# Cached keys and values: one gather of 4 KB rows of four keys per step, with the mask in their order

**Trace summary.** How to read it: one execution, slowest core, us unless ns; L and a number is a source line. 1 busy time by engine, 2 the same in 40 slices (tenths; PEclk the granted TensorE clock), 3 DMA queues, 4 the chain that set the end, 5 groups by cost and what they waited for, 6 DMA issues and landing times.

```text
span 1190.3 us, 19890 instructions
## 1 busy us (share of the span) xinstructions
PE 1157.3 (97%) x6864; PEld 1015.2 (85%) x6864; DVE 931.2 (78%) x2294; ACT 758.3 (64%) x2017; POOL 886.9 (75%) x957
## 2 busy tenths in 40 slices
PE   7789999999999999999999999999999999999997
PEld 4568888888888888888888888888888888888886
DVE  6678778878778878787788787887787877887875
ACT  3356657756667666666677566676666756775763
POOL 6677778777787778877787777877778777877751
PEclk9799999999999999999999999999999999999999
DMA  5232112210122011121021101220112210011100
GB/s 198 84 115 82 36 32 76 66 42 23 32 89 66 25 37 40 68 71 36 28 80 49 59 20 36 89 63 27 37 30 77 72 36 26 29 36 54 37 28 27
DMA packets 19770, 64.20 MB, mean 54 GB/s; under 512 B 5203, under 2 KB 5459, under 8 KB 17622
## 3 DMA queue, kind: packets, MB, share of 16 engines
q0 software_dynamic: 12800, 34.10, 9.7%
q1 hardware_dynamic: 6726, 28.58, 6.6%
q10 hardware_dynamic: 144, 0.26, 0.1%
HBM read 60.82 MB, written 2.10 MB: 53 GB/s over the span
## 4 chain that ended last, share of the span: by engine, by line
PE 78%; POOL 13%; DVE 4%; issue 2%; DMA 1%; ACT 1%; POOLq 0%; SPq 0%; DVEq 0%; ACTq 0%
PE ps_s L406 10%; PE ps_r L260 10%; PE ps_r L261 10%; PE ps_r L262 10%; PE ps_o L260 6%; PE ps_o L261 6%; PE ps_o L262 6%; PE ps_s L261 5%; PE ps_s L262 5%; PE ps_s L260 5%; POOL prob L902 4%; POOL kv_raw L884 3%; PE ps_r L368 2%; PE ps_r L375 2%; POOL wqkv_lo L924 2%
## 5 line engine op out<-in xcount | busy, mean ns | idle before, releaser
L902 POOL TENSOR_SCALAR prob<-prob,inv_sum 128x640 f32<-128x640 f32 x256 | 247.9, 974 | 147.8 <-DVE inv_sum L791 147.8
L780 DVE CUSTOM_DVE_ANT_0 prob<-ps_s,mask 128x640 f32<-128x640 f32 x256 | 209.6, 819 | 172.9 <-PE ps_s L262 172.9
L884 POOL DMA_INDIRECT kv_raw<-kv,idx x256 | 259.3, 1013 | 85.4 <-issue 81.1
L562 ACT ACTIVATE prob<-prob,neg_max,rs 128x640 f32<-128x640 f32 x256 | 236.6, 924 | 104.1 <-DVE neg_max L786 93.1
L571 ACT ACTIVATE pT_hi<-ps_s 128x512 fp32r<-128x512 f32 x256 | 139.0, 597 | 138.5 <-PE ps_s L406 138.5
L260 PE MATMUL ps_r<-wqkv_hi,x1T_hi 128*128 128x512 f32 (+1 forms) x512 | 179.8, 351 | 0.0
L406 PEld LDWEIGHTS ps_s<-eye,prob 128*128 128x128 f32 x1280 | 147.4, 141 | 31.8 <-POOL prob L902 14.0
L406 PE MATMUL ps_s<-eye,prob 128*128 128x128 f32 x1280 | 164.7, 273 | 9.8 <-POOL prob L902 9.6
L262 PE MATMUL ps_r<-wqkv_hi,x1T_lo 128*128 128x512 f32 (+1 forms) x512 | 174.1, 340 | 0.0
L261 PE MATMUL ps_r<-wqkv_lo,x1T_hi 128*128 128x512 f32 (+1 forms) x512 | 173.2, 338 | 0.0
L666 DVE TENSOR_TENSOR pT_lo<-ps_s,pT_hi 128x512 fp32r<-128x512 f32 x256 | 164.2, 683 | 5.8 <-ACT pT_hi L571 1.7
(11 more groups left out here) (159 smaller groups left out, 2686.3 us busy)
## 6 DMA issues: line engine op xcount, KB each, us to landing
wqkv_raw<-wqkv SPq DMA_DIRECT2D x8, 1536.0 KB, 7.0
wo_raw<-wo SPq DMA_DIRECT2D x8, 1024.0 KB, 4.8
kv_raw<-kv,idx POOLq DMA_INDIRECT x256, 2.8
out<-acc SPq DMA_DIRECT2D x8, 256.0 KB, 2.1
wo_raw<-WT SPq DMA_DIRECT2D x4, 256.0 KB, 4.6
acc<-x SPq DMA_DIRECT2D x1, 1024.0 KB, 5.6
acc<-x SPq DMA_DIRECT2D x4, 256.0 KB, 3.9
acc<-xT SPq DMA_DIRECT2D x3, 256.0 KB, 5.1
```

What stands on the lines that cost most here:

```text
L562: nc.scalar.activation(prob[:, h], prob[:, h], ACT.Exp, scale=rs[:, b % 2, h:h + 1], bias=neg_max[:, h:h + 1], accum_out=row_sum[:, h:h + ...
L780: v.tensor_tensor_reduce(out=prob[:, h].rearrange("p (a n) -> p a n", a=2), in0=ps_s[:, 2 * (h % 2):2 * (h % 2) + 2, 0:NH], in1=mask[:, b] ...
L884: q.indirect_dma_start(out=kv_raw[:, b % 2, t], out_offset=None, in_=kv, in_offset=bass.IndirectOffsetOnAxis(ap=idx[:, n:n + 1], axis=0)). ...
L902: q.tensor_scalar(prob[:, h], prob[:, h], inv_sum[:, h:h + 1], 1.0, ALU.mult, ALU.mult).then_inc(prob_ready, 1)
```

**Starting point.**

| | us |
|---|---|
| median of three runs (1193.59, 1192.55, 1182.31) | 1192.55 |
| profiled execution, its own time | 1192.08 |
| span of its profile | 1190.3 |
| PE busy (97% of the span) | 1157.3 |
| DVE busy (78%) | 931.2 |
| POOL busy (75%) | 886.9 |
| ACT busy (64%) | 758.3 |

**Reference program.**

```python
x = x + (x @ W.T + b + (x @ A[adapter]) @ Bm[adapter] * 2)         # B=8, T=128, 512 features
q = rope(rmsnorm(x @ Wq.T, q_norm_w), pos)                         # 32 heads of 128
k = rope(rmsnorm(x @ Wk.T, k_norm_w), pos); v = x @ Wv.T           # 8 heads of 128
kc = k_cache[block_table].reshape(8, 512, 8, 128)                  # 16 pages of 32 keys
vc = v_cache[block_table].reshape(8, 512, 8, 128)
scores = einsum('bqhd,bkhd->bhqk', q, repeat(concat(kc, k), 4)) * SCALE
scores = where(key < cache_seqlens or key is new, scores, -1e30)   # lengths 207 to 1644
x = x + (softmax(scores) @ repeat(concat(vc, v), 4)) @ Wo.T
```

**Modification.** The cache is seen as rows of 4 KB, four neighbouring keys with their values, and one gather fetches 128 such rows: key 4*p + t now lies in partition p of tile t. For that VectorE works out another index per partition (the page of partition p among the sequence's sixteen, times 8, plus the quad within the page) from the table as it arrives, and rearranges the row of key numbers, from which the mask is made, into the same order. The index tile has one column for a sequence instead of four. The adapter gathers no longer wait for the cache indices, which have their own semaphore.

```diff
--- before.py
+++ after.py
@@ -39,6 +39,8 @@
 PAGES, PSIZE, NPP = 64, 32, 16
 L = PSIZE * NPP
 CT = L // P
+QUADS = PSIZE // CT
+PGRP = P // PSIZE
 NT = CT + 1
 NKEY = L + P
 NH = NKEY // 2
@@ -88,8 +90,11 @@
         cos_k = sb("cos_k", [P, B, D])
         sin_k = sb("sin_k", [P, B, D])
         eye = sb("eye", [P, P])
-        idx_f = sb("idx_f", [P, B * CT])
-        idx = sb("idx", [P, B * CT], I32)
+        idx_f = sb("idx_f", [P, B])
+        idx = sb("idx", [P, B], I32)
+        table_diff = sb("table_diff", [P, B, CT - 1])
+        quad_ge = sb("quad_ge", [P, CT - 1])
+        quad = sb("quad", [P, 1])
         minus_half = sb("minus_half", [P, 1 + REP])
 
 
@@ -162,6 +167,9 @@
         key_t = flat[:, B * HALF:B * HALF + L]
 
 
+        key_pos = wo_raw[:, 0]
+        kv_quads = kv.rearrange("(r t) n -> r (t n)", t=CT)
+
         ints_in = sem("ints_in")
         consts_in = sem("consts_in")
         keys_in = sem("keys_in")
@@ -184,6 +192,9 @@
         table_step = sem("table_step")
         TABLE_STEPS = 3 + 2 * 4
         idx_ready = sem("idx_ready")
+        quad_step = sem("quad_step")
+        kv_idx_ready = sem("kv_idx_ready")
+        pos_permuted = sem("pos_permuted")
         ones_ready = sem("ones_ready")
         lwhi_ready = sem("lwhi_ready")
         lwlo_ready = sem("lwlo_ready")
@@ -253,7 +264,7 @@
 
         def gathered(a, b):
 
-            return (a - b) * (8 * CT) + (b // 2 + 1) * (16 * CT)
+            return (a - b) * 8 + (b // 2 + 1) * 16
 
         def split3(pe, o, w_hi, w_lo, m_hi, m_lo, first, last):
 
@@ -670,13 +681,29 @@
                 low(xT_lo[b % PT_SLOTS], xT_b[b], xT_hi[b % PT_SLOTS]).then_inc(xTlo_ready, 1)
 
 
+            def quad_pages():
+
+                pages = table_f.rearrange("p (b t) -> p b t", t=CT)
+                v.tensor_tensor(table_diff[:], pages[:, :, 1:CT], pages[:, :, 0:CT - 1], ALU.subtract).then_inc(quad_step, 1)
+                for t in range(1, CT):
+                    v.tensor_scalar(quad_ge[:, t - 1:t], part_in_page, float(t * QUADS), None, ALU.is_ge).then_inc(quad_step, 1)
+                dve.wait_ge(quad_step, CT)
+                for t in range(1, CT):
+                    v.scalar_tensor_tensor(out=idx_f[:], in0=table_diff[:, :, t - 1], scalar=quad_ge[:, t - 1:t],
+                                           in1=pages[:, :, 0] if t == 1 else idx_f[:], op0=ALU.mult, op1=ALU.add).then_inc(quad_step, 1)
+                    v.scalar_tensor_tensor(out=quad[:], in0=quad_ge[:, t - 1:t], scalar=-float(QUADS),
+                                           in1=part_in_page if t == 1 else quad[:], op0=ALU.mult, op1=ALU.add).then_inc(quad_step, 1)
+                    dve.wait_ge(quad_step, CT + 2 * t)
+                v.tensor_scalar(idx_f[:], idx_f[:], float(QUADS), quad[:], ALU.mult, ALU.add).then_inc(quad_step, 1)
+                dve.wait_ge(quad_step, 3 * CT - 1)
+                v.tensor_copy(idx[:], idx_f[:]).then_inc(kv_idx_ready, 1)
+
             v.memset(h_b[:], 1.0).then_inc(ones_ready, 1)
             dve.wait_ge(ints_in, 16)
             then(v.tensor_copy(small_f[:], small_i[:]))
             then(v.tensor_scalar(a_idx[:], adapter_f, float(P), part, ALU.mult, ALU.add))
-            then(v.tensor_scalar(b_idx[:], adapter_f, float(R), part, ALU.mult, ALU.add))
-            then(v.tensor_scalar(idx_f[:], table_f, float(PSIZE), part_in_page, ALU.mult, ALU.add))
-            v.tensor_copy(idx[:], idx_f[:]).then_inc(idx_ready, 1)
+            v.tensor_scalar(b_idx[:], adapter_f, float(R), part, ALU.mult, ALU.add).then_inc(idx_ready, 1)
+            quad_pages()
 
             split_xT(0)
             for k in range(KT):
@@ -703,9 +730,14 @@
 
             def masks(batches):
 
-                dve.wait_ge(keys_in, 16)
+                if batches[0] == 0:
+                    dve.wait_ge(keys_in, 16)
+                    for t in range(CT):
+                        v.tensor_copy(key_pos[:, t * P:(t + 1) * P].rearrange("p (i t r) -> p i t r", i=PGRP, t=CT),
+                                      key_t.rearrange("p (t i r q) -> p i t r q", t=CT, i=PGRP, q=CT)[:, :, :, :, t]).then_inc(pos_permuted, 1)
+                    dve.wait_ge(pos_permuted, CT)
                 for b in batches:
-                    then(v.tensor_scalar(mask[:, b, 0:L], key_t, seq_f[:, b:b + 1], MASKED, ALU.is_ge, ALU.mult))
+                    then(v.tensor_scalar(mask[:, b, 0:L], key_pos, seq_f[:, b:b + 1], MASKED, ALU.is_ge, ALU.mult))
                 then(v.memset(mask[:, batches[0]:batches[-1] + 1, L:NKEY], 0.0))
 
             def split_wqkv(g):
@@ -879,10 +911,8 @@
 
             def gather(b):
 
-                for t in range(CT):
-                    n = b * CT + t
-                    q.indirect_dma_start(out=kv_raw[:, b % 2, t], out_offset=None, in_=kv,
-                                         in_offset=bass.IndirectOffsetOnAxis(ap=idx[:, n:n + 1], axis=0)).then_inc(kv_in[b % 2], 16)
+                q.indirect_dma_start(out=kv_raw[:, b % 2].rearrange("p t n -> p (t n)"), out_offset=None, in_=kv_quads,
+                                     in_offset=bass.IndirectOffsetOnAxis(ap=idx[:, b:b + 1], axis=0)).then_inc(kv_in[b % 2], 16)
 
             def gather_B(b):
                 if b >= NB:
@@ -939,6 +969,7 @@
                                      in_offset=bass.IndirectOffsetOnAxis(ap=a_idx[:, b:b + 1], axis=0)).then_inc(a_in, 16)
             for b in range(NB):
                 gather_B(b)
+            pool.wait_ge(kv_idx_ready, 1)
             gather(0)
 
             pool.wait_ge(consts_in, 32)
@@ -973,7 +1004,7 @@
                         if bg == 0:
 
                             pool.wait_ge(kv_in[bn % 2], gathered(s + 1, bn))
-                            q.tensor_scalar(idx_f[:], idx_f[:], float(PAGES * PSIZE), 1.0, ALU.add, ALU.mult).then_inc(idx_step, 1)
+                            q.tensor_scalar(idx_f[:], idx_f[:], float(PAGES * QUADS), 1.0, ALU.add, ALU.mult).then_inc(idx_step, 1)
                             pool.wait_ge(idx_step, g * 2 + 1)
                             q.tensor_copy(idx[:], idx_f[:]).then_inc(idx_step, 1)
                             pool.wait_ge(idx_step, g * 2 + 2)
```

**Predicted.** The prediction took TensorE to bound the kernel where the change acts. Its terms, 8 us for late probabilities and 1.5 us at the start less 0.5 us of VectorE's work, took 1192.5 to 1183.5 us, range 1174 to 1192.

**After the run.** Change in run time: -1.2%.

Over 15 runs each the kernel before took 1190.81 us (median, 1181.53 to 1193.59) and the kernel after 1176.82 us (1167.73 to 1177.89): the ratio is 0.9884, with a 95% interval of 0.9862 to 0.9905. That is 14.0 us less by the medians.

What follows compares the result with a forecast made beforehand.

Steps and rivals of the forecast that it cites:

- TensorE bounds the kernel, with one per cent to give back: Between 300 and 1050 us TensorE is busy 148 to 149 of every 150 us; only its waiting can be given back.
- most of the freed 258 us are off the path: In the 64 steps, 192 fewer gathers free about 258 us of GpSimd, nearly all becoming longer waits for VectorE's inverse sums.
- The term for the late probabilities: In steps where GpSimd also splits the next weights, TensorE waits 9.6 us for probabilities in 17 places; 8 us counted as gain.
- The term for the start: At the start, cache transposes waiting 1.6 us for the second gather, and adapter gathers freed of two VectorE operations: 1.5 us gained.
- VectorE's added work: A dozen small operations for quad indices and four mask copies cost VectorE roughly 3 us, 0.5 us of it counted as loss.
- the transfer may be longer without harm: Gathers are issued about a step before use, against 2.8 us to landing, so some us longer hurts nobody.
- The rival: One gather of 4 KB rows holds GpSimd 4 us, as four did; nothing freed, 1197 us; no separate chance given.

**Why the prediction was right, and which terms were too small.**

The prediction was 1183.5 us with a range of 1174 to 1192; 1176.82 us was measured, inside it and on the side that was forecast. The gain was 9.0 us by the forecast, from a base of 1192.5, and 14.0 us by the medians of 15 runs, from 1190.81; the likelier outcome by its chances, a change within 1% (0.58), did not come, but the less likely one, faster by over 1% (0.36), with a ratio of 0.9884 (0.9862 to 0.9905). The mechanism was right and its size too small. The main cause is the one it named: three gather instructions less per step free GpSimd (its gathers take 96.7 us with their idle time instead of 344.7), and this pays only where GpSimd hands the probabilities to TensorE too late. That is so in seven of the 64 steps, those that come right behind the splitting of the next group's weights: they fell from 18.71 to 17.21 us on average, 10.5 of the 15.1 us between the two profiles. Three small operations of GpSimd whose results nothing reads, put into these seven steps alone to fill the freed time, made them 18.76 us again; the same operations in other steps, 186 us of them in all, cost nothing; and the kernel before, with two of its four small gathers moved further back in these steps, had them at 17.24 us on average.

- That TensorE bounds the kernel, with one per cent to give back: right that it bounds, somewhat too tight as a cap. It was shown busy for 148 to 149 of 150 us before and for 149.9 to 150 after, but 5.4 of the 15.1 us came out of time in which it was shown busy (1157.3 us before, 1151.9 after).
- That most of the freed 258 us are off the path: right. 248 us were freed, 15 us were gained; GpSimd's wait for the inverse sums grew from 147.8 to 238.3 us, and its wait for TensorE ahead of the split of the cached values from 4.2 to 149.2 us.
- The term for the late probabilities, 8 us: too small. It took the matmuls' wait of 9.6 us and a discount, because another wait was to end soon after. The seven steps gave 10.5 us. The row of the weight loads, 14.0 us before and 2.8 after, a difference of 11.2 us, was the better measure, and no other wait took its place. One of these steps lost 1.53 us against the kernel after, and in it the weight loads' row shows 1.5 us and the matmuls' row 1.1: the first part of the wait is drawn as busy. The Trainium skill, "Perfetto Trace Analysis", section "Tensor Engine Instruction (MATMUL, LD_WEIGHTS)", says that the profiler estimates the end of such an instruction from its size and does not observe it; the trace agrees, with these 1.1 us shown of the 1.53 lost.
- The term for the start, 1.5 us: too small. The first step ends 3.06 us earlier. In the first 95 us the weight loads waited 1.9 us for the second gather's rows and 1.2 us for a late probability; only 0.3 us of the latter remain. The prediction counted the first, and had the second within the 8 us. The adapter gathers' wait for their indices fell from 6.3 to 5.7 us. That these make up the 3.06 us is not shown: two profiles with the same start as the kernel before ended it 1.0 us apart, and other waits of the start moved both ways.
- VectorE's added work, 0.5 us: no loss shows. Its busy time grew by 1.6 us, and the first step still ends 3.06 us earlier. What it costs by itself was not measured.
- That the transfer may be longer without harm: right. A gather lands 4.4 us after its issue instead of 2.8, and no matmul waits for it any more.
- The rival, that GpSimd's time for a gather follows its bytes and the run takes 1197 us: wrong. Four times the bytes took 1153 ns on average instead of 1013, and in an ordinary step the same 1.10 us as the first gather of a step before.
- Not in the sum at all: 1.5 us over the 55 other steps, 0.03 us each. It isn't GpSimd's time, as these steps went from 944.8 us in the kernel after to 943.1 with 186 us of GpSimd's time put back in them. What it is stays open.

The rows of the start, before:

```profile
PEld ps_r L368 <- DMA kv_raw<-kv,idx: 1.9, 1, 1.9
...
PEld ps_s L406 <- POOL prob L902: 1.2, 1, 1.2
```

and after:

```profile
PEld ps_s L417 <- POOL prob L932: 0.3, 1, 0.3
```

**What to carry to other kernels.**

An engine with 25% idle time can still be the one that is late, in the few steps in which its periodic work (here the weights' low parts, once in eight steps) meets its ordinary work: measure the length of every step, and not the mean, and price a change by those that stick out. For such a burst it can be enough to move work out of the way: with two of the four small gathers moved further back, these steps took 120.7 us in all, and with the new layout of the cache 120.5. Of a wait of TensorE, the row of the weight loads was the better size here (11.2 us less after the change) and the row of the matmuls a lower bound (8.5 us less).

**What the runs showed of the hardware.**

One instruction that gathers 128 rows cost GpSimd nearly the same for rows of 1 KB and of 4 KB: 1013 and 1153 ns on average over the run. The place of the gather counts for more than its bytes. In an ordinary step of the kernel before, the first of four took 1.10 us and the others 0.95, and in the kernel after the only one takes 1.10; right behind the low parts of the weights it is 1.62 and 1.63 us. The rows land 2.8 us after the issue for 128 KB and 4.4 us for 512 KB.

VectorE can stand still while GpSimd works, and this lengthens the start. In the profile of the kernel after (VectorE's operation, GpSimd's, and VectorE's next long one):

```profile
34.44 4.39 DVE L677 TENSOR_TENSOR pT_lo<-kv_raw,pT_hi 128x512 fp32r<-128x512 f32 x1 [0.54 <-ACT pT_hi L528]
```

```profile
34.66 3.61 POOL L954 TENSOR_TENSOR wqkv_lo<-wqkv_raw,wqkv_hi 128x768 fp32r<-128x768 f32 x2
```

```profile
39.95 6.75 DVE L677 TENSOR_TENSOR wqkv_lo<-wqkv_raw,wqkv_hi 128x768 fp32r<-128x768 f32 x2
```

In another profile, of the kernel after with filler operations on GpSimd in later steps and none in this stretch, VectorE's first operation is over before GpSimd's begins at 35.25 us, and the other one before GpSimd's table multiplications begin at 40.42:

```profile
34.42 0.69 DVE L681 TENSOR_TENSOR pT_lo<-kv_raw,pT_hi 128x512 fp32r<-128x512 f32 x1
```

```profile
38.71 1.85 DVE L681 TENSOR_TENSOR wqkv_lo<-wqkv_raw,wqkv_hi 128x768 fp32r<-128x768 f32 x2
```

So they took 0.69 instead of 4.39 us and 1.85 instead of 6.75. In the longer start VectorE's operation, with two operands in SBUF, lasts until GpSimd's two, of 3.61 us together, are over. The Trainium skill, "SBUF — State Buffer", section "SBUF: two separate sides", has one pair of ports that VectorE, when both its inputs are in SBUF, shares with a GpSimd operation that reads SBUF: one holds the pair for a whole instruction while the other blocks. The trace agrees for these pairs. By the same section the one that starts first gets it; by the records VectorE's operation began 0.22 us ahead of GpSimd's and was still the one that waited.

TensorE then waits up to 5.2 us for VectorE's sums. Behind that wait the granted clock is 0.50 from 50 to 57.8 us, the lower of its two levels (1.2 GHz), and a 512-column matmul starts every 0.43 us instead of every 0.23; in the other profile it is 1.00 between 50 and 60 us. The first step ends at 87.29 us in the one and at 77.51 in the other.

The overlap of the first pair doesn't make this difference by itself. In the profile of the kernel before, 1192.08 us long, that operation of VectorE took 0.69 us, over before GpSimd's began, and the start was long all the same. What the four profiles with the long start have in common is the second overlap: VectorE's low parts of the weights took 6.2 to 7.7 us beside GpSimd's table multiplications, and 1.8 us in the two profiles with the short one. No run varied it, so that it is the cause fits all six profiles but is not shown.
